# Feed-forward products ahead of the value products, their evictions on VectorE, and a second way to divide the last three batches

## The diff under test

On TensorE the k and r products of both FFNs, and the transposes of steps 9, 11 and 12, stand ahead of the value products of their step, and the second context product moves from step 8 to step 10. The ReLU of k goes from ScalarE to VectorE. The r product is copied from bank 4 to SBUF by VectorE, and ScalarE's tanh reads the copy. The layer norm in front of the second FFN is applied by GpSimd in two operations and not by ScalarE. Batches 13 to 15 are transposed to a layout by tokens on TensorE, divided there by VectorE, and transposed back, with no DMA. The diff, cut:

```diff
-            return Places(c1=8, T=2, M=3, Y=4, ..., k1=9, r1=10, kT=11, qT=12, v1=13, mid=5)
+            return Places(c1=10, T=2, M=3, Y=4, ..., k1=9, r1=10, kT=11, qT=12, v1=13, mid=5)
+        LATE = NB - 3
# SyncE
-                if there(e):
+                if there(e) and e < LATE:
                     part_values(z, e, 1)
-                    part_values(z, b, 0)
+                    if b < LATE:
+                        part_values(z, b, 0)
# GpSimd
+            def ln3_apply(j):
+                _, mom, _, rs = stats[3]
+                hold(pool, ffn[1]["hT"], j - 1)
+                pool.tensor_tensor(hn2[:, :, :], x3[:, :, :], mom[:, 0, :].unsqueeze(2).to_broadcast([P, NC, D]),
+                                   ALU.subtract).then_inc(sub3.sem, 1)
+                hold(pool, rstd[3], j)
+                hold(pool, sub3, j)
+                pool.tensor_tensor(hn2[:, :, :], hn2[:, :, :], rs[:, :].unsqueeze(2).to_broadcast([P, NC, D]),
+                                   ALU.mult).then_inc(ln[3].sem, NC)
...
                 if E:
                     rsqrt_var(3, e)
+                if E and not draining(i):
+                    ln3_apply(e)
                 if L:
...
                     rope_by_cos(z, l)
                     rope_by_sin(z, l)
# ScalarE
+            def gates_copied(f, j, k):
+                hold(act, f["r_sb"], k)
+                act.activation(f["gate_sb"]..., r_sb[:, :], ACT.Tanh, scale=0.5).then_inc(f["gate"].sem, 1)
-                    if n == at.k1 and S:
-                        hold(act, f2["act"], e - 1)
-                        relu(f1, s)
-                    if n == 8 and E and not draining(i):
-                        ln_apply(3, e, x3, hn2)
-                        gates(f1, s)
+                        gates_copied(f1, s, s - 2)
-                    if n == 11 and E:
-                        hold(act, f1["act"], s)
-                        relu(f2, e)
-                        gates(f2, e)
+                        gates_copied(f2, e, e)
+                    if n == 2 and E and e >= LATE:
+                        cT_copy(z, e, e - LATE)
# VectorE
+            def relu(f, j):
+                hold(dve, f["k"], j)
+                dve.tensor_scalar(k_relu[:, :], PS[:, 4, :], 0.0, None, ALU.max).then_inc(f["relu"].sem, 1)
+            def r_copy(f, j):
+                hold(dve, f["r"], j)
+                dve.tensor_copy(r_sb[:, :], PS[:, 4, :]).then_inc(f["r_sb"].sem, 1)
...
+                if E and e >= LATE:
+                    normalise(z, e - LATE, 1)
-                if E:
+                if E and e < LATE:
                     divide(z, e)
...
-                elif E:
-                    ln_shift(3, e)
...
                     mix(f1, s)
                 if L:
                     rope_sum(z, l)
+                if S:
+                    hold(dve, f2["act"], e - 1)
+                    relu(f1, s)
                 if A and E:
                     q_sums(a, 2)
+                if S:
+                    hold(dve, f2["gate"], e - 1)
+                    r_copy(f1, s)
...
                     mix(f2, e)
                 if L:
                     split_kq(z, l, 0)
+                if E:
+                    hold(dve, f1["act"], s if S else NB - 1)
+                    relu(f2, e)
+                if L:
                     split_kq(z, l, 1)
+                if E:
+                    hold(dve, f1["gate"], s if S else NB - 1)
+                    r_copy(f2, e)
...
+                if B and b >= LATE:
+                    normalise(z, b - LATE, 0)
# TensorE
                         if B and n == at.k1 + 1:
                             hold(pe, f1["relu"], s)
                         if B and n == at.r1 + 1:
-                            hold(pe, f1["gate"], s)
+                            hold(pe, f1["r_sb"], s - 2)
                         if E and n == 12:
                             hold(pe, f2["relu"], e)
                         if E and n == 13:
-                            hold(pe, f2["gate"], e)
+                            hold(pe, f2["r_sb"], e)
                         proj_half(a, p, n, not B)
                     if B and A:
                         scores(z, b, n)
...
+                    # moved here from behind the value products, in this order:
+                    # ffn_T(f2) n=9, kq_T(0) n=11, kq_T(1) n=12, context(a, 1) n=10,
+                    # ffn_k(f1) n=9, ffn_r(f1) n=10, ffn_k(f2) n=11, ffn_r(f2) n=12
...
                     if B and n >= 1:
                         weigh_values(z, b, n - 1, 1 - p)
+                    if n == 1 and E and e >= LATE:
+                        u_transposes(z, e, 1)
+                    if n == 2 and E and e >= LATE:
+                        c_transposes(z, e - LATE)
+                    if n == 15 and B and b >= LATE:
+                        u_transposes(z, b, 0)
```

More of the change, by code:

```diff
@@ L115, in hybrid_block @@
         k_max = sb("k_max", [P, PAIRS])
-        shifts = [sb(f"shift{n}", [P, NC]) for n in range(4)]
+        shifts = [sb(f"shift{n}", [P, NC]) for n in range(3)]
         M_sb = sb("M_sb", [P, D])
@@ L127, in hybrid_block @@
         k_relu = sb("k_relu", [P, N])
+        r_sb = sb("r_sb", [P, N])
         k_act = [sb(f"k_act{n}", [P, N]) for n in range(2)]
@@ L183, in hybrid_block @@
         rstd = [sig(f"rstd{n}") for n in range(5)]
-        shift_ok = [sig(f"shift_ok{n}") for n in range(4)]
+        shift_ok = [sig(f"shift_ok{n}") for n in range(3)]
+        sub3 = sig("sub3")
         h1_T, h1_sb, h1_sp = sig("h1_T"), sig("h1_sb"), sig("h1_sp", 2)
@@ L200, in hybrid_block @@
                 ("gate", 1), ("v", 1), ("x", 2))})
+            if n < 2:
+                ffn[n]["r_sb"] = sig(f"f{n}_r_sb")
             ffn[n].update(mixed=mixed[min(n, 1)], k_act=k_act[min(n, 1)], gate_sb=gate[min(n, 1)])
@@ L212, in hybrid_block @@
                 ("k_in0", 128), ("k_in1", 128), ("q_in0", 128), ("q_in1", 128),
-                ("s_mm", 16), ("s_exp", 16), ("pv", 16), ("pv_sb", 2), ("c_in", 64), ("c_rcp", 1), ("u_T", 2), ("u_norm", 4),
+                ("s_mm", 16), ("s_exp", 16), ("pv", 16), ("pv_sb", 2), ("u_T", 2), ("u_norm", 4),
                 ("ct_ps", 1), ("ct_sb", 1), ("o_mm", 1), ("x2_in", 16), ("x3_ok", 1), ("out_st", 16))})
+        att[0].update(c_in=sig("b_c_in", 64), c_rcp=sig("b_c_rcp"))
         sh_mm, sh_exp = sig("sh_mm", 16), sig("sh_exp", 16)
@@ L232, in places @@
                 return Places(c1=8, T=2, M=3, Y=4, h1T=5, h3T=3, pb=4, hT1=8, k1=10, r1=11, kT=12, qT=13, v1=14, mid=5)
-            return Places(c1=8, T=2, M=3, Y=4, h1T=5, h3T=0, pb=3, hT1=7, k1=9, r1=10, kT=11, qT=12, v1=13, mid=5)
+            return Places(c1=10, T=2, M=3, Y=4, h1T=5, h3T=0, pb=3, hT1=7, k1=9, r1=10, kT=11, qT=12, v1=13, mid=5)
         def filling(i):
@@ L641, in gates @@
                    .then_inc(f["gate"].sem, 1)
+            def gates_copied(f, j, k):
+                hold(act, f["r_sb"], k)
+                act.activation(f["gate_sb"][:, :, :].rearrange("p c d -> p (c d)"), r_sb[:, :], ACT.Tanh, scale=0.5)\
+                   .then_inc(f["gate"].sem, 1)
             def h1_copy(j, p):
@@ L645, in h1_copy, with cT_copy @@
                 act.activation(h1T[p][:, :], PS[:, 4, :], ACT.Copy).then_inc(h1_sb.sem, 1)
-            def cT_copy(z, j):
-                hold(act, z["ct_ps"], j)
+            def cT_copy(z, j, k):
+                hold(act, z["ct_ps"], k)
+                hold(act, z["o_mm"], j - 1)
                 act.activation(cT[:, :], PS[:, 4, :], ACT.Copy).then_inc(z["ct_sb"].sem, 1)
@@ L779, in guarded_b @@
                     exp_scores(att[1], i, n)
-                cT_copy(att[1], i)
+                cT_copy(att[1], i, i)
                 scale_mu(ffn[2], i)
@@ L969, in pv_copy, with normalise @@
                 hold(dve, z["pv"], b, 8 * u + 8)
-                if z is att[0]:
+                if z is att[1]:
+                    hold(dve, z["u_T"], b, u - 1)
+                elif b <= LATE:
                     hold(dve, z["c_in"], b - 1)
                 else:
-                    hold(dve, z["u_T"], b, u - 1)
+                    hold(dve, z["u_T"], b - 1 - LATE)
                 dve.tensor_copy(U[u][:, :], PS[:, 6, :]).then_inc(z["pv_sb"].sem, 1)
-            def normalise(z, b, u):
+            def normalise(z, k, u):
                 src = PS[:, 7, :].rearrange("p (c h r) -> p c h r", c=NC, h=8)
-                hold(dve, z["u_T"], b, u + 1)
+                hold(dve, z["u_T"], k, u + 1)
                 dve.reciprocal(den_rcp[:, :, :], src[:, :, :, 1]).then_inc(z["u_norm"].sem, 1)
-                hold(dve, z["u_norm"], b, 2 * u + 1)
+                hold(dve, z["u_norm"], k, 2 * u + 1)
                 dve.tensor_tensor(c_tok[:, :, 64 * u:64 * u + 64].rearrange("p c (h d) -> p c h d", h=8),
@@ L1124, in fused @@
                     ln_norm(1, s, x1, hn1)
+                if B and draining(i):
+                    pv_copy(z, b, 0)
                 if E and draining(i):
```

(71 more changed lines are left out.)

## The program it belongs to

```python
x = x + attn_a(layernorm(x), w_qkv, w_out, b_out)         # linear attention, 16 heads of 64
x = x + ffn(layernorm(x), W_r, W_k, W_v, mu_r, mu_k)
x = x + attn_b(layernorm(x), W_Q, W_K, W_V, W_O)          # softmax attention, 16 heads of 8, rotary
x = x + ffn(layernorm(x), W_r, W_k, W_v, mu_r, mu_k)      # the same weights

# ffn(x):
x_prev = x shifted by one token, zeros first
xr = mu_r * x + (1 - mu_r) * x_prev
xk = mu_k * x + (1 - mu_k) * x_prev
out = sigmoid(xr @ W_r.T) * (square(relu(xk @ W_k.T)) @ W_v.T)
```

## Baseline

| what | value |
| --- | --- |
| median of 3 runs | 1057.42 us (1057.36 to 1058.03) |
| the profiled execution, and its span | 1057.29 us, 1055.5 us |
| TensorE busy (share of the span) | 955.3 us (91%) |
| VectorE busy | 671.1 us (64%) |
| ScalarE busy | 765.6 us (73%) |
| GpSimd busy | 422.4 us (40%) |
| one full iteration, 590.5 to 650.1 us | 59.60 us, of them TensorE 57.66, VectorE 40.81, ScalarE 47.37, GpSimd 25.82 |
| draining stretch, 955 to 996 us | 41.00 us, of them TensorE 35.25 |
| draining stretch, 996 to 1030 us | 34.00 us, of them TensorE 22.89 |

### One profiled run, no edit

The page is one execution under the profiler, slowest core; times in us unless marked ns, Lnnn a source line. Parts: engine busy times, 40 slices in busy tenths (PEclk is TensorE's granted clock), DMA queues, the critical chain, the costliest instruction groups (busy, mean ns, idle before and its releaser), DMA issues.

```text
span 1055.5 us, 21055 instructions
## 1 busy us (share of the span) xinstructions
PE 955.3 (91%) x8119; PEld 516.9 (49%) x8119; DVE 671.1 (64%) x1488; ACT 765.6 (73%) x879; POOL 422.4 (40%) x306
## 2 busy tenths in 40 slices
PE   5987889999999999999999999999999999798863
PEld 3775535455554545455454545455454545233222
DVE  5666537577675847577675857667675746856433
ACT  4555666878787787878787787878787787485850
POOL 3757252625343352625343352624443351403000
PEclk9999999999999999999999999999999999898985
DMA  5102222223131322223131322223131222232310
GB/s 169 29 12 91 61 69 83 80 75 107 52 114 47 91 74 79 90 71 110 54 112 48 83 78 82 91 71 111 48 103 51 71 81 81 70 91 75 95 41 15
DMA packets 67057, 80.62 MB, mean 76 GB/s; under 512 B 13313, under 2 KB 39810, under 8 KB 66946
## 3 DMA queue, kind: packets, MB, share of 16 engines
q1 hardware_dynamic: 66946, 79.15, 25.5%
HBM read 16.19 MB, written 20.97 MB: 35 GB/s over the span
## 4 chain that ended last, share of the span: by engine, by line
PE 68%; ACT 14%; DVE 9%; issue 3%; POOL 2%; SPq 1%; DMA 1%; ACTq 0%; DVEq 0%
PE PS L1457 18%; PE PS L1274 8%; PE PS L1413 7%; ACT work L599 6%; PE PS L1276 5%; PE PS L1275 5%; PE PS L1330 4%; PE PS L1381 3%; PE PS L1269 3%; PE PS L1374 3%; PE PS L1351 3%; PE PS L1368 2%; ACT hn L626 2%; PE PS L1430 2%; PE PS L1473 2%
## 5 line engine op out<-in xcount | busy, mean ns | idle before, releaser
L599 ACT ACTIVATE work<-PS 128x2048 f32<-128x2048 f32 x208 | 390.6, 1878 | 2.4 <-issue 0.6
L1457 PE MATMUL PS<-work,v 128*32 128x512 f32 x2048 | 278.2, 616 | 6.3 <-DVE U L974 5.2
L593 ACT ACTIVATE work<-PS 128x512 f32<-128x512 f32 x256 | 152.0, 597 | 163.2 <-PE PS L1276 161.0
L398 POOL TENSOR_TENSOR rs<-ve,half_neg 128x4 f32<-128x4 f32 x64 | 65.3, 1021 | 384.7 <-DVE ve L818 384.7
L411 POOL TENSOR_TENSOR work<-work,q_rcp 128x1024 f32<-128x1024 f32 x64 | 121.9, 1905 | 122.7 <-DVE q_rcp L870 122.7
L1274 PE MATMUL PS<-wqk,h1h 128*128 128x512 f32 x256 | 122.7, 479 | 25.7 <-ACT gate L640 13.4
L1413 PE MATMUL PS<-q_st,k_st 32*128 32x512 f32 x832 | 105.6, 496 | 1.8 <-ACT work L599 0.3
L1276 PE MATMUL PS<-wqk,h1l 128*128 128x512 f32 x256 | 102.3, 400 | 0.0
L1275 PE MATMUL PS<-wqk,h1h 128*128 128x512 f32 x256 | 102.2, 399 | 0.0
L867 DVE TENSOR_REDUCE q_sum<-work 128x16 f32<-128x1024 f32 x64 | 77.7, 1214 | 12.0 <-ACT work L593 11.8
L1330 PEld LDWEIGHTS PS<-work 128*64 128x64 f32 x2048 | 65.2, 138 | 41.0 <-ACT work L593 33.9
(11 more groups left out here) (144 smaller groups left out, 1589.3 us busy)
## 6 DMA issues: line engine op xcount, KB each, us to landing
qkv_scratch<-qkv_sb SPq DMA_DIRECT2D x16, 768.0 KB, 3.6
k_st<-k_hi SPq DMA_DIRECT2D x128, 64.0 KB, 2.1
k_st<-k_lo SPq DMA_DIRECT2D x128, 64.0 KB, 2.1
q_st<-q_hi SPq DMA_DIRECT2D x128, 64.0 KB, 2.1
q_st<-q_lo SPq DMA_DIRECT2D x128, 64.0 KB, 2.1
parted<-U SPq DMA_DIRECT2D x64, 128.0 KB, 2.8
xa<-in_attn_a_x SPq DMA_DIRECT2D x16, 256.0 KB, 2.9
xr<-in_attn_a_x SPq DMA_DIRECT2D x16, 256.0 KB, 3.1
```

Source lines behind the costliest of these rows:

```text
L398: pool.tensor_tensor(rs[:, :], ve[:, :], half_neg[:, :], ALU.pow).then_inc(rstd[n].sem, 1)
L593: act.activation((EQ, EK)[r // 2][c % 2][:, (r % 2) * 512:(r % 2) * 512 + 512], PS[:, bank, :], ACT.Exp)\
L599: act.activation(probs[n % 2], PS[:, 0:4, :], ACT.Exp).then_inc(z["s_exp"].sem, 1)
L1457: mm = pe.matmul(PS[32 * h:32 * h + 32, 6, :], v_flat[p][:, kc, at:at + 32], probs[n % 2][:, h, :], start=(n % 8 == 0), stop=(n % 8 == 7), ...
```

## Expected

The prediction took TensorE as the limit, busy 57.66 of 59.60 us in a full iteration. With full iterations near 0, 1057.4 - 12 (division) - 1 gave about 1044 us, range 1032 to 1056.

## On the chip

About level: a run takes 0.29% less time than it did.

The changed kernel took 1054.93 us (median of nine runs, 1050.7 to 1057.51); the kernel before took 1057.2 us in the nine runs beside it (1055.37 to 1058.03). The ratio is 0.9971, with a 95% interval of 0.9958 to 0.9984: faster by 0.3%, between 2 and 3 us, where 13 us were forecast. The profiled execution took 1053.18 us, with a span of 1051.4 us.

A forecast was written before the change was run, and what follows sets the result against it.

The forecast's parts named there:

- The full iterations give almost nothing: Twelve full iterations: up to 22 us possible, but VectorE's order keeps TensorE waiting; -0.7 to +0.5 us each, near 0 in sum.
- the mix that frees bank 7 in step 9: Full iterations, step 9: TensorE waits for VectorE's mix; within the -0.7 to +0.5 us put on each iteration.
- A step that I had only in part: Full iterations: GpSimd's two operations, 1 us each, precede its rotary products, so VectorE's rotary sum starts about 1 us later.
- The division saves 4 us in each of three batches: Last three batches: about 3.5 us of new operations replace a chain of 8; 4 us saved each, 12 in all.
- The draining iterations only gain: Draining iterations: the shorter division chain saves 12 us, little of it hidden, as TensorE has idle time there.
- The copy ahead of the last tanh costs nothing: End of the last batch: the extra copy lies beside the value product and costs nothing.
- 1 us without a source: Sum of the forecast: a further 1 us taken off after the 12 us, with no place named.
- The way to the other side that I had named: Twelve iterations: GpSimd and VectorE hold each other up, step 9's ReLU 1.5 us late, +18 against -12, 1063 us; slower 0.11.

## Afterwards

### Why the prediction was right in direction and four times too large

**The main cause of the measured outcome.** The change is a gain and a loss that nearly cancel. The new division of the last three batches, put alone into the kernel before, took it from 1057.3 to 1050.0 us. The rest of the change, without that division, took it to 1061.3 us. The cause of that loss is VectorE's program order while the pipeline drains (iterations 16 to 19): with its copy of r, which is new, put behind the second FFN's mix and its copy of the value sums put back behind the second FFN's layer norm, the changed kernel took 1048.5 us (ratio to the kernel before 0.9927, against 0.9971 for the change as made), and the four draining iterations 140.5 us instead of 147.4, where the kernel with the division alone took 140.3. Some 1.6 of those 6.9 us are a higher clock in that execution and not the order.

**The full iterations give almost nothing: right, and the reason given is borne out.** I forecast that TensorE would wait for VectorE as long as it had for ScalarE, because VectorE's ReLU stands behind the rotary sum, which GpSimd's two new operations delay. TensorE waited 18.4 us in ten iterations, 18.1 before, and an iteration took 59.60 us, 59.63 before. 5.1 us of it is for that ReLU, and another 5.1 for the mix that frees bank 7 in step 9, which I had also named. With only the ReLU put ahead of the rotary sum an iteration took 59.01 us and the kernel 1048.05. Some of the room was there, about 0.6 us in each, and one place in the order closed it. GpSimd's part is read from the traces and was not tested by itself: its rotary products began 2.1 us later in the iteration than before, and VectorE waited 0.16 to 0.83 us for them in front of the rotary sum, 3.8 us in ten iterations, against none before. A step that I had only in part: the rotary sum took 2.04 or 2.05 us in all ten, with GpSimd splitting h1 beside it, and 1.50 to 2.05 us, 1.71 in the mean, in the kernel before. In iteration 16 with GpSimd idle it took 1.21 us.

**The division saves 4 us in each of three batches: the term that was mis-sized.** Put alone into the kernel before, the new division measured 2.5, 0.0 and 4.9 us for the three, 7.4 in sum instead of 12. I took durations from the chain of waits, and the chain shows the longest path, not by how much it is longer than the next one. The path itself I had right: from the copy of the last value sums to the output product it fell from 8.23 to 3.87 us in the last batch, and that batch alone had nothing beside it. The three output products of the kernel before, in its timeline, with TensorE's wait for the divided values in brackets:

```profile
951.13 1.64 PE L1473 MATMUL PS<-W7T,cT 128*128 128x128 f32 x8 [2.18 <-DVE cT L991]
...
995.22 1.13 PE L1473 MATMUL PS<-W7T,cT 128*128 128x128 f32 x8 [0.74 <-DVE cT L991]
...
1029.60 2.05 PE L1473 MATMUL PS<-W7T,cT 128*128 128x128 f32 x8 [8.30 <-DVE cT L991]
```

At 995 us the DMA and the reciprocal, 6.1 us of chain, ran beside TensorE's scores and value products, which ended only 0.74 us sooner. Taking the division away could give 0.74 us there, less the new transposes (two groups in that iteration's first steps, 0.66 us each), and it gave nothing. The output products started 1.7, 0.0 and 4.35 us earlier, against waits of 2.18, 0.74 and 8.30. The three waits sum to 11.2 us, before anything is paid for the new operations; I forecast 12 after paying for them.

**The draining iterations only gain: wrong, and this is the larger miss.** The forecast charged them nothing for the new orders. I looked for the price of the new orders in the full iterations alone. In iteration 16 VectorE stood idle for 3.32 us in front of the copy of the first FFN's r product, with the second FFN's mix ready behind it, and the iteration became 5.6 us longer. In a full iteration VectorE stands idle in front of the same copy for 2.32 us, and it costs nothing: the mix behind it ends at 622.66 us, and TensorE comes to k's transposes at 622.80, after a q and k product that the draining iterations don't have. There the same order is on the path. With the copy behind the mix 3.1 us of it came back. The copy of the value sums, which the change had moved ahead of the second FFN's layer norm, gave 1.1 us more in iteration 16 and the 0.8 us lost in iteration 18 when put back. The last 1.6 us came in that execution from a granted clock of 1.00 instead of 0.5 to 0.6 at the start of iteration 16, so whether the order costs them stays open. TensorE's new order was the rival for this loss: with TensorE's order in the draining iterations put back as well, the time rose from 1048.5 to 1057.9 us.

**The copy ahead of the last tanh costs nothing: right.** At the end of the last batch the gate is there at 1043.48 us, and the value product ends at 1043.66.

**The range.** It ran from 1032 to 1056 and held 1054.93 only near its upper end. The division gave 4.6 us less than forecast, and the orders took 7.1 us in the draining iterations (147.40 against 140.31 us with the division alone), against 1.9 us more than forecast ahead of them (2.85 us in the profiled execution, where the sum had 1 us without a source): 9.8 us of the 11 between 1044 and 1055. Both misses lie in the draining iterations, whose gain I had taken as the safe part of the sum. That the time still fell inside the range owes nothing to the reasoning: the loss while draining was not among the terms of the forecast. The way to the other side that I had named, a ReLU that comes 1.5 us late in each full iteration, did not come either: TensorE waited at most 0.96 us for it.

### What to carry to other kernels

Before a step of the chain of waits is counted as a saving, read how long the engine at its end really waited for it: that wait bounds how much sooner the engine can go on, and the path beside it may end just as late. When work moves to an engine that is filled in program order, ask at every phase of the pipeline, the full one and the draining one, what it will wait for there and what is ready behind it; an order tuned for the full iterations can cost more in four others than it gives. And when a change has several parts, the sum of their effects says little about any: here the best part alone was worth more than twice the whole.

### What the runs showed of the hardware

VectorE's layer norm took four times as long beside GpSimd's rotary products. The layer norm of a batch (four operations of 128x128, from SBUF to SBUF) took 1.11 us alone, and 4.33 us while GpSimd made its rotary products, in the timeline of the changed kernel:

```profile
902.46 4.33 DVE L845 TENSOR_SCALAR hn<-x,mom,rs 128x128 f32<-128x128 f32 x4
...
902.91 2.36 POOL L432 TENSOR_TENSOR mask_cos<-qkv_sb,cos_t 128x1024 f32<-128x1024 f32 x1
...
910.96 1.11 DVE L845 TENSOR_SCALAR hn<-x,mom,rs 128x128 f32<-128x128 f32 x4
```

VectorE's mixes, which read PSUM, took 0.74 us in a full iteration beside GpSimd's products (612.93 us) and in iteration 16 beside none (914.09 us). The Trainium skill, in "SBUF — State Buffer", section "Who interferes with whom", says that the two engines share one pair of SBUF ports, held by one of them for a whole instruction, and that VectorE needs it in its two-port modes or with two inputs in SBUF; the trace agrees, with 4.33 against 1.11 us. GpSimd pays too: its second operation on h1 took 2.13 us where VectorE's rotary sum was already running (615.31 us), and 1.28 us in the kernel before, where it started ahead of that sum (615.19 us).

TensorE's clock fell after its waits. In iteration 16 it waited 2.19 us in front of the output product at 897.17 us and 3.38 us for that layer norm, and the granted clock was low after both: 0.69 from 897.0 to 902.5 us, and 0.66 in the second stretch below. From the windows of the changed kernel (stretch, length, busy time of PE, PEld, DVE, ACT and POOL, granted clock, DMA share, GB/s):

```profile
889.00:897.00 8.00, 5.97 (x44) 3.12 (x42) 5.55 (x5) 4.16 (x5) 0.00 (x0) 1.00 0.18 47
...
907.00:919.00 12.00, 8.21 (x34) 2.82 (x34) 6.26 (x11) 3.88 (x4) 1.51 (x2) 0.66 0.09 24
```

From 915 to 921 us, after a wait of 3.79 us, it was 0.50 or 0.51, and from 922 us 1.00. Eight value products took 1.94 us at 917.64 us and 1.06 at 921.65. So a wait of TensorE can be paid for again in slower products behind it, in the kernel before (0.50 from 912 to 916 us) as in the changed one. It does not follow each time: with VectorE's two copies put later the clock was 1.00 from 898 to 904 us, behind the same wait of 2.19 us. The Trainium skill, in "TensorE: Matmul & The Clock Gate", section "What's actually happening", has two levels of that clock, 1.2 and 2.4 GHz; by the rows the long products ran at the lower one.
